# Gated cross attention: batch 0's probabilities take one route through DRAM, and the first stage is put in another order

### What does this kernel compute?

```python
memory_proj = einsum('bme,de->bmd', ctx, W_mem)
scores = einsum('bnd,bmd->bnm', x, memory_proj) / sqrt(512)
attn = softmax(scores)
memory_context = einsum('bnm,bmd->bnd', attn, memory_proj)
gate = sigmoid(einsum('bnf,df->bnd', concat([x, memory_context]), W_gate) + b_gate)
out = rmsnorm(x + gate * memory_context) * norm_w
```

### What does the change do?

Batch 0 now treats all four tiles as the other batches do: four flips, two stores and two loads; the TensorE transposes and the identity are gone. TensorE runs all scores right behind the first products and both halves of `gate_weights` behind them. The load of ctx transposed goes ahead of the second half of the gate weights; the load of ctx of batch 1 goes behind the round trip. ScalarE divides batch 0's rows by their sums (VectorE did), and GpSimd makes the remainders of the second half of the gate weights (VectorE did). ScalarE's and VectorE's lists are put in the matching order.

```diff
-                sp.wait_ge(flip_done, PAIR if b == 0 else TN * b - PAIR + PAIR * (h + 1))
+                sp.wait_ge(flip_done, TN * b + PAIR * (h + 1))
...
+            load_ctxt(0)
             for i in range(2):
                 ks = slice(KD + 2 * i, KD + 2 * i + 2)
                 sp.dma_start(wgt_raw[:, ks, :], w_gate_t[:, ks, :]).then_inc(wg2_loaded[i], 16)
-            load_ctxt(0)
...
             load_ctxt(1)
-            load_ctx(1)
-            store_blocks(0, 0)
-            load_moved(0, 0)
+            for h in range(TN // PAIR):
+                store_blocks(0, h)
+            for h in range(TN // PAIR):
+                load_moved(0, h)
...
             sp.dma_start(normw[:, :], norm_w.partition_broadcast(P)).then_inc(normw_loaded, 16)
+            load_ctx(1)
...
             remainders_of_ctxt(0)
+            for k in range(KD):
+                pool.wait_ge(wg2_hi_done, k + 1)
+                remainder(wg2_lo[:, k, :], wgt_raw[:, KD + k, :], wg2_hi[:, k, :], wg2_ready, 1)
...
+            def first_normalise(n):
+                act.wait_ge(inv_done, n + 1)
+                act.wait_ge(exp_done, n + 1)
+                nc.scalar.activation(prob[:, n, :], prob[:, n, :], ACT.Copy, scale=inv_sum[:, n:n + 1])\
+                    .then_inc(prob_ready, 1)
...
                 xw_first_part(0, e)
+            wg2_first_parts()
             ctx_first_parts(0)
+            for n in range(TN - 1):
+                exponentials(0, n)
+            first_normalise(0)
+            exponentials(0, TN - 1)
+            for n in range(1, TN):
+                first_normalise(n)
             wgm_first_part(0)
+            xt_first_parts(1, range(1))
+            wgm_first_part(1)
+            xt_first_parts(1, range(1, KD))
             for n in range(TN):
-                exponentials(0, n)
-            wgm_first_part(1)
-            xt_first_parts(1, range(KD))
-            ctxt_first_parts(1)
+                pt_first_part(0, n)
...
             first_products()
-            gate_weights(0)
             all_scores(0)
-            gate_weights(1)
+            for e in range(KE):
+                gate_weights(e)
             gate_x(0, 2)
             gate_x(0, 3)
-            pe.wait_ge(ident_done, 1)
-            for n in range(PAIR, TN):
-                transposes(0, n)
             xw(1)
             attend_ctx(0)
...
-            wgm_remainder(0)
             row_max(0, 0)
             row_max(0, 1)
             row_max(0, 2)
-            normalise(0, 0)
+            inverse_sum(0, 0)
             row_max(0, 3)
+            inverse_sum(0, 1)
+            inverse_sum(0, 2)
             flip(0, 0)
-            normalise(0, 1)
+            inverse_sum(0, 3)
             flip(0, 1)
-            normalise(0, 2)
-            normalise(0, 3)
+            flip(0, 2)
+            flip(0, 3)
+            wgm_remainder(0)
             wgm_remainder(1)
+            for n in range(TN):
+                pt_remainder(0, n)
```

More of the change, by code:

```diff
@@ L112, in bass_gated_cross_attention @@
         eps = sb("eps", [P, 1])
-        ident = sb("ident", [P, P])
         warm = sb("warm", [P, 512], BF16)
@@ L166, in bass_gated_cross_attention @@
         prob_ready = sem("prob_ready")
-        pt_done = sem("pt_done")
         pt_hi_done = sem("pt_hi_done")
@@ L189, in bass_gated_cross_attention @@
         stored = [sem(f"stored{i}") for i in range(len(LAST_PIECES))]
-        zero_done = sem("zero_done")
-        ident_done = sem("ident_done")
         warm_done = sem("warm_done")
@@ L228, in load_rows @@
                 sp.dma_start(rows[:, :, :], x[b].rearrange("(t p) d -> p t d", p=P)).then_inc(x_loaded, 16)
-            def trips(b, h):
-                return b if h == 0 else b - 1
             def store_blocks(b, h):
-                sp.wait_ge(flip_done, PAIR if b == 0 else TN * b - PAIR + PAIR * (h + 1))
-                if trips(b, h) > 0:
-                    sp.wait_ge(moved_loaded[h], 16 * trips(b, h))
+                sp.wait_ge(flip_done, TN * b + PAIR * (h + 1))
+                if b > 0:
+                    sp.wait_ge(moved_loaded[h], 16 * b)
                 for q in range(QN):
@@ L242, in load_moved @@
             def load_moved(b, h):
-                sp.wait_ge(blocks_stored[h], 16 * QN * (trips(b, h) + 1))
+                sp.wait_ge(blocks_stored[h], 16 * QN * (b + 1))
                 if b > 0:
                     sp.wait_ge(pt_ready, TN * b)
+                else:
+                    sp.wait_ge(wg2_ready, KD)
                 sp.dma_start(moved[:, h].rearrange("p q t s i -> p (q t s i)"),
@@ L300, in _ @@
         def _(pool):
-            nc.gpsimd.memset(ident[:, :], 0.0).then_inc(zero_done, 1)
             nc.gpsimd.memset(minus_half[:, :], -0.5).then_inc(consts_done, 1)
             nc.gpsimd.memset(eps[:, :], EPS).then_inc(consts_done, 1)
-            pool.wait_ge(zero_done, 1)
-            nc.gpsimd.affine_select(out=ident[:, :], in_=ident[:, :], compare_op=ALU.not_equal, fill=1.0,
-                                    base=0, pattern=[[-1, P]], channel_multiplier=1).then_inc(ident_done, 1)
             def remainder(lo, raw, hi, ready, slices):
@@ L368, in _ @@
             remainders_of_ctxt(0)
+            for k in range(KD):
+                pool.wait_ge(wg2_hi_done, k + 1)
+                remainder(wg2_lo[:, k, :], wgt_raw[:, KD + k, :], wg2_hi[:, k, :], wg2_ready, 1)
+            pool.wait_ge(consts_done, 2)
             remainders_of_ctx(0)
-            pool.wait_ge(consts_done, 2)
             remainders_of_xt(1)
@@ L392, in _, with wg2_first_parts @@
                 nc.scalar.activation(wg1_hi[:, k, :], wgt_raw[:, k, :], ACT.Copy).then_inc(wg1_hi_done, 1)
-            for k in range(KD):
-                act.wait_ge(wg2_loaded[k // 2], 16)
-                nc.scalar.activation(wg2_hi[:, k, :], wgt_raw[:, KD + k, :], ACT.Copy).then_inc(wg2_hi_done, 1)
+            def wg2_first_parts():
+                for k in range(KD):
+                    act.wait_ge(wg2_loaded[k // 2], 16)
+                    nc.scalar.activation(wg2_hi[:, k, :], wgt_raw[:, KD + k, :], ACT.Copy).then_inc(wg2_hi_done, 1)
             def ctxt_first_parts(b):
@@ L450, in exponentials @@
                                      accum_out=row_sum[:, n:n + 1]).then_inc(exp_done, 1)
[L452 to L456, removed]
+            def first_normalise(n):
[3 more added lines that the diff above has]
+                    .then_inc(prob_ready, 1)
             def pt_first_part(b, n):
-                act.wait_ge(moved_loaded[n // PAIR], 16 * (b + 1 if n < PAIR else b))
+                act.wait_ge(moved_loaded[n // PAIR], 16 * (b + 1))
                 nc.scalar.activation(in_tile_order(pt_hi, n), moved[:, n // PAIR, :, n % PAIR], ACT.Copy)\
@@ L503, in _ @@
                     .then_inc(wmt_hi_done, 1)
-            for n in range(PAIR, TN):
-                pt_first_part_from_bank(n)
-            for n in range(PAIR):
-                pt_first_part(0, n)
+            ctxt_first_parts(1)
             for e in range(KE):
@@ L638, in all_scores @@
                     scores(b, TN - 1, e)
[L640 to L645, removed]
             def attend_ctx(b):
@@ L780, in _ @@
                 remainder(wg1_lo[:, k, :], wgt_raw[:, k, :], wg1_hi[:, k, :], wg1_ready)
-            for k in range(KD):
-                dve.wait_ge(wg2_hi_done, k + 1)
-                remainder(wg2_lo[:, k, :], wgt_raw[:, KD + k, :], wg2_hi[:, k, :], wg2_ready)
             def wgm_remainder(e):
@@ L793, in row_max, with inverse_sum, normalise @@
                     .then_inc(max_done, 1)
-            def normalise(b, n):
+            def inverse_sum(b, n):
                 dve.wait_ge(exp_done, TN * b + n + 1)
                 nc.vector.reciprocal(inv_sum[:, n:n + 1], row_sum[:, n:n + 1]).then_inc(inv_done, 1)
+            def normalise(b, n):
+                inverse_sum(b, n)
                 dve.wait_ge(inv_done, TN * b + n + 1)
@@ L847, in flip @@
                 dve.wait_ge(prob_ready, TN * b + n + 1)
-                before = b if h == 0 else b - 1
-                if before > 0:
-                    dve.wait_ge(blocks_stored[h], 16 * QN * before)
+                if b > 0:
+                    dve.wait_ge(blocks_stored[h], 16 * QN * b)
                 nc.vector.transpose(flipped[:, h, :, n % PAIR].rearrange("p c s i -> p s c i"),
@@ L853, in flip @@
                     .then_inc(flip_done, 1)
[L855 to L859, removed]
             def pt_remainder(b, n):
-                dve.wait_ge(pt_hi_done, TN * b + (n + PAIR if b == 0 else n) + 1)
+                dve.wait_ge(pt_hi_done, TN * b + n + 1)
                 remainder(in_tile_order(pt_lo, n), moved[:, n // PAIR, :, n % PAIR], in_tile_order(pt_hi, n), pt_ready)
@@ L913, in _ @@
                                                op1=ALU.subtract).then_inc(wmt_ready, 1)
[L914 to L917, removed]
             for e in range(KE):
```

### What does the profiler show before the change?

The page is one execution under the profiler, slowest core; times in us unless marked ns, Lnnn a source line. Parts: engine busy times, 40 slices in busy tenths (PEclk is TensorE's granted clock), DMA queues, the critical chain, the costliest instruction groups (busy, mean ns, idle before and its releaser), DMA issues.

```text
span 171.0 us, 2114 instructions
## 1 busy us (share of the span) xinstructions
PE 163.8 (96%) x738; PEld 133.9 (78%) x738; DVE 101.9 (60%) x175; ACT 77.7 (45%) x163; POOL 70.2 (41%) x79
## 2 busy tenths in 40 slices
PE   7999999999999999999999999999999999999960
PEld 2578888888888888888888888888888888888960
DVE  0568669493379967411389979012299888025792
ACT  3567856761591265415651476015160573113641
POOL 1000831990197296604930498505000593003831
PEclk9999999999999999999999999999999999999997
DMA  3999772589122796464303855340004666510041
GB/s 106 291 358 416 306 242 55 182 246 424 79 83 60 266 310 206 184 202 170 123 0 95 213 185 201 127 166 0 0 0 108 167 222 245 187 58 2 4 184 61
DMA packets 13643, 27.93 MB, mean 163 GB/s; under 512 B 1344, under 2 KB 5696, under 8 KB 13248
## 3 DMA queue, kind: packets, MB, share of 16 engines
q1 hardware_dynamic: 13488, 27.66, 48.3%
q10 hardware_dynamic: 144, 0.13, 0.2%
HBM read 19.92 MB, written 7.86 MB: 162 GB/s over the span
## 4 chain that ended last, share of the span: by engine, by line
PE 88%; DMA 2%; DVE 2%; POOL 2%; issue 2%; ACT 2%; POOLq 0%; DVEq 0%; ACTq 0%
PE work L547 15%; PE work L545 15%; PE work L546 15%; PE gate L547 12%; PE gate L545 12%; PE gate L546 12%; DMA xt_raw<-x_t_dram 2%; PE work L564 1%; PE work L569 1%; PE work L574 1%; PE gate L585 1%; PE gate L590 1%; PE gate L581 1%; DVE v L816 1%; POOL rstd L337 1%
## 5 line engine op out<-in xcount | busy, mean ns | idle before, releaser
L328 POOL TENSOR_TENSOR rows<-v,rows 128x512 f32<-128x512 f32 x11 | 14.2, 1294 | 43.0 <-DVE v L816 42.9
L547 PE MATMUL gate<-wg_hi,xt_lo 128*128 128x512 f32 (+1 forms) x60 | 22.5, 375 | 0.0
L546 PE MATMUL gate<-wg_lo,xt_hi 128*128 128x512 f32 (+1 forms) x60 | 22.5, 375 | 0.0
L545 PE MATMUL gate<-wg_hi,xt_hi 128*128 128x512 f32 (+1 forms) x60 | 22.5, 375 | 0.0
L765 DVE TENSOR_TENSOR ct_lo<-work,ct_hi 128x512 fp32r<-128x512 f32 x8 | 5.5, 691 | 27.4 <-ACT ct_hi L466 27.4
L310 POOL TENSOR_TENSOR ctxt_lo<-ctxt_raw,ctxt_hi 128x512 fp32r<-128x512 f32 x8 | 13.2, 1667 | 18.2 <-ACT ctxt_hi L402 18.2
L425 ACT ACTIVATE z<-z 128x512 f32<-128x512 f32 (+1 forms) x17 | 10.1, 602 | 20.8 <-DVE z L808 20.8
L310 POOL TENSOR_TENSOR ctx_lo<-ctx_raw,ctx_hi 128x512 fp32r<-128x512 f32 x8 | 10.2, 1289 | 22.9 <-ACT ctx_hi L411 22.9
L310 POOL TENSOR_TENSOR xt_lo<-xt_raw,xt_hi 128x512 fp32r<-128x512 f32 x12 | 16.0, 1367 | 6.6 <-ACT xt_hi L420 6.5
L466 ACT ACTIVATE ct_hi<-work 128x512 fp32r<-128x512 f32 x8 | 4.8, 598 | 29.8 <-PE work L547 29.8
L449 ACT ACTIVATE prob<-work,neg_max 128x512 f32<-128x512 f32 x16 | 10.9, 686 | 10.0 <-DVE neg_max L792 10.0
(11 more groups left out here) (95 smaller groups left out, 394.2 us busy)
## 6 DMA issues: line engine op xcount, KB each, us to landing
rows<-x_dram SPq DMA_DIRECT2D x4, 1024.0 KB, 5.9
out_dram<-rows SPq DMA_DIRECT2D x15, 256.0 KB, 2.1
blocks<-raw_then_blocks SPq DMA_DIRECT2D x28, 128.0 KB, 2.3
raw_then_blocks<-blocks SPq DMA_DIRECT2D x7, 512.0 KB, 3.9
xt_raw<-x_t_dram SPq DMA_DIRECT2D x3, 1024.0 KB, 7.2
ctxt_raw<-ctx_t_dram SPq DMA_DIRECT2D x4, 512.0 KB, 5.1
ctx_raw<-ctx_dram SPq DMA_DIRECT2D x4, 512.0 KB, 3.4
xt_raw<-x_t_dram SPq DMA_DIRECT2D x4, 256.0 KB, 5.4
```

The costliest lines, as they stand in the source:

```text
L328: nc.gpsimd.tensor_tensor(rows[:, n, cols], v[:, n % 2, cols], rows[:, n, cols], ALU.add)\
L545: nc.tensor.matmul(bank, w_hi, m_hi, start=start, stop=False)
L546: nc.tensor.matmul(bank, w_hi, m_lo, start=False, stop=False)
L547: return nc.tensor.matmul(bank, w_lo, m_hi, start=False, stop=stop)
```

### What were the times without the change?

| what | us |
|---|---|
| profiled execution / its span | 172.8 / 171.0 |
| TensorE busy | 163.8 (96%) |
| TensorE in 17.0 to 34.0 us, busy | 17.00, clock 1.00 |
| TensorE in 34.0 to 140.0 us, busy | 106.00, clock 1.00 |
| VectorE / ScalarE / GpSimd busy | 101.9 / 77.7 / 70.2 |
| chain that ended last, TensorE's share | 88% |
| first `gate_weights` matmul begins | 16.96 |
| first score matmul begins | 19.69 |
| first `gate_x(0, 2)` matmul begins | 27.87 |
| first `attend_ctx(0)` matmul begins | 39.67 |
| last of batch 0's "lo" probabilities written | 38.86 |

### What did the forecast say?

TensorE, busy without a gap from 17.0 to 140.0 us, was taken to bound the kernel: 172.7 - 0.88 (transposes) + 0.2 (waits) = 172.0 us, with 171.5 to 172.7 in 8 cases of 10.

### What happened to the run time?

The edit hardly moved the run time (-0.25%).

| | median us | lowest to highest | executions |
|---|---|---|---|
| before | 172.67 | 172.48 to 172.84 | 8 |
| changed | 172.33 | 171.71 to 172.70 | 8 |

The ratio is 0.9975, 95% interval 0.9964 to 0.9985: 0.43 us less by the ratio, between 0.26 and 0.62. The median fell by half of the 0.67 us that were forecast. The changed kernel's executions lie 1.0 us apart, those of before 0.36.

A forecast was written before the change was run, and what follows sets the result against it.

The forecast's parts named there:

- The transposes' 0.88 us: On TensorE, eight removed transposes: 1.11 us to the second matmul behind them, of which 0.23 stays, so 0.88 us gained.
- The wait of 0.1 to 0.2 us ahead of the scores: At the first scores, TensorE is free at 16.96 us, operands stand near 17.0: a wait of 0.1 to 0.2 us.
- The wait of up to 0.1 us ahead of `gate_x`: Before gate_x, VectorE reads gate[2] behind four flips at about 27.2 to 27.9 us: a wait of up to 0.1 us.
- over a microsecond to spare, and no wait: Before attend_ctx near 38.8 us, the second pair's parts are ready by 36.5 to 37.5 us, so TensorE doesn't wait.
- The way to the other side that was named: Second pair's round trip about 3 us longer, attend_ctx waits some 2 us, end 174.0 us; slower by over 0.2%: 0.10.
- All else only changes places: On TensorE, everything except the eight removed transposes is only reordered; no size of its own.
- nothing downstream changes in order: Behind the changed stretch the order stays the same, so the gain should stay to the end.

### Why the prediction came out half right

The main cause of the outcome: the change gains about 1.1 us, and in most executions gives back about half of it in a wait for batch 0's probabilities, which come back from DRAM late. The load of their second half now runs beside the load of the first, and 2 MB of other loads are issued right behind it. With those loads, and one of 1 MB queued behind them, held back until the probabilities had landed, and nothing else altered, the kernel took 171.54 us, where the changed kernel took 172.17 and the kernel before 172.76 beside it. Of the changed kernel's 20 executions 16 took longer than 171.83 us, the slowest of the twelve in which the trip was undisturbed or nothing waited for it.

- **The direction and the range** (faster, 171.5 to 172.7 us) held. The point, 172.0, was 0.33 us under the first median (172.33) and 0.17 under the later one (172.17). That it came so close is in part luck: a wait of about 0.5 us and a gain of 0.28 us, neither of them forecast, work against each other.
- **The transposes' 0.88 us** were right. TensorE reached the reader of the probabilities 0.84 us earlier (38.83 us against 39.67). 0.88 less 0.10 of wait at the scores would be 0.78; the other 0.06 came in steps of a few hundredths along the way.
- **The wait of 0.1 to 0.2 us ahead of the scores** was 0.10, but by another path. The forecast had the context's arrival set the date, and its own rows (14.52 + 1.15 + 0.55 + 0.65) give 16.87 us, before TensorE came at 16.96. In fact the context was done at 14.76, ScalarE idled until x times W_mem was finished (15.58), and the weight load of the first score waited 0.25 us for the last operand. That the size fits is luck.
- **The wait of up to 0.1 us ahead of `gate_x`**, for VectorE to read a bank behind the four flips, did not come: VectorE had read the bank by 27.38 us, TensorE came at 27.95.
- **The failed step is the forecast that batch 0's probabilities would be back from DRAM with "over a microsecond to spare, and no wait".** It took the two legs of the round trip, 3.6 us from the first store to the load and 3.4 us from there to its use, from a trace in which one pair of tiles made the trip. With two pairs the second pair's store leg became 4.1 us (first store at 27.42, load issued at 31.54), and its load leg 4.6 us in one execution and 5.8 in another. The margin was 0.73 us in the first and was overrun by 0.68 in the second. In the median the wait costs about 0.5 us: taking the probabilities without waiting for the trip gave 171.72 us, an undisturbed trip 171.54, against 172.17. Loads behind were not new: in the kernel before, 1.5 MB were issued behind the one load (bias, x's rows and the norm's weights, from 32.01 us on), and it took 3.4 us. Two loads with nothing behind took 4.2 us, and two loads with 2 MB behind 4.6 to 5.8, so the loads behind did not act alone. The queue's order stood in the diff; what the transfers do to one another was not weighed.
- **The way to the other side that was named** was this very trip, about 3 us longer than its rows, with 2 us of wait and 174.0 us in the end. In one execution the trip did run 3.0 us longer (27.41 to 37.40 us, against 3.6 + 3.4), but it cost 0.68 us of wait and not 2, since the margin took the rest.
- **"All else only changes places" and "nothing downstream changes in order"** missed a gain. In the kernel before, VectorE paused 0.36 us longer ahead of the last batch's first gated context, in both traces of it, and 0.28 us of that reached the end. The change took four entries (six operations fewer, two waits more) from VectorE's list ahead of that place, and the pause was gone; four memsets of one column, put in at the start where VectorE is idle, brought it back to 1.12 us of idle time. So the sum that the runs support is 172.7 - 0.84 - 0.28 + 0.5 = 172.1 us.

By the Trainium skill ("DMA: Bandwidth & Descriptors", section "Two DMAs through the same engine are not ordered") the descriptors in one queue of one DMA engine start in order but are pipelined. The traces agree: a load issued at 31.57 us was used at 37.40 with 2 MB issued behind it, and one issued at 31.58 at 35.74 with nothing behind it. Why one execution takes 4.6 us for it and another 5.8 stays open, and so does which of the loads behind does the harm.

What the pause is made of is not proven, but the traces point one way. They record one packet of instructions (8 KB) in this stretch. In the kernel before it starts at 156.57 us, 0.65 us after the late instruction (155.92), and with the four memsets at 155.29, again 0.65 us after it (154.64). In the changed kernel it does not come there (154.71) but at 158.04. In all eight traces it starts behind the start of the 193rd entry of VectorE's list (waits counted) and ahead of the 194th, and the late instruction is the 192nd; in the changed kernel VectorE reaches the 192nd while it is still busy with an instruction begun at 156.75 us, and no pause shows. Which engine a packet is for, the profile does not say. The Trainium skill ("Runtime: NRT & Kernel Launch", section "Instruction fetch mechanics") says that an engine's instructions are fetched in blocks while it runs, and that crossing a block's end is mostly hidden. A pause of 0.42 us that moves with the count of instructions and sits beside such a packet would fit an end that isn't hidden, since VectorE was idle there and had to go on at once.

The transposes alone, left out of the kernel before without a substitute, gave 0.6 us and not 0.88. There TensorE waited 0.26 us for the remainders of batch 0's probabilities, since VectorE made them while GpSimd was at work. The change also cured that: in it the same two remainders took 1.29 us and not 2.38.

### What carries over to other kernels?

The time of a transfer read from a trace holds for the traffic that it had there: where a change puts more transfers beside it or behind it, hold the transfers that nobody needs yet until the urgent one has landed, or leave more margin (here the trip ran 1.7 us longer than its rows in one execution and 3.0 in another). When a change leaves executions further apart than before, profile a typical one: here the fastest showed no wait at all. And a gain of a few tenths can come from an instruction list that only became shorter, so compare the idle times in the tail too before the whole difference is put down to the change.

### What did the runs show of the hardware?

- Loads issued after another load slowed it. With another load of 512 KB issued 2.1 us ahead of it, a load of 512 KB was used after 4.6 and 5.8 us in two executions with 2 MB issued behind it, and after 4.2 us with nothing behind it (all issued at 31.54 to 31.58 us). With no such load ahead and 1.5 MB behind, it took 3.4 us.
- VectorE's remainders from one tile in SBUF against another took 0.65 us each with GpSimd idle, but 1.7 us each while GpSimd subtracted as well (in the kernel before, one of two took 0.68 and the other 1.78). With nothing of batch 0 waiting for the trip, four of them took 6.93 us under GpSimd's:

```profile
31.44 6.93 DVE L759 TENSOR_TENSOR pt_lo<-raw_then_blocks,pt_hi 128x512 fp32r<-128x512 f32 x4 [1.39 <-ACT pt_hi L460]
...
28.92 5.50 POOL L303 TENSOR_TENSOR xt_lo<-xt_raw,xt_hi 128x512 fp32r<-128x512 f32 x4 [4.11 <-ACT xt_hi L417]
34.61 3.21 POOL L303 TENSOR_TENSOR ctxt_lo<-ctxt_raw,ctxt_hi 128x512 fp32r<-128x512 f32 x2 [0.19 <-ACT ctxt_hi L399]
```

  The Trainium skill ("SBUF — State Buffer", section "Terms") says that the two engines share a pair of ports, which one holds for a whole instruction while the other is blocked; these rows agree.
- An instruction of VectorE started 0.42 us late for no wait that the profile shows, where it was the 192nd entry of VectorE's list (four traces), and on time where it was the 188th (four traces).
